# Differential attention with routed experts: own tokens as the first tile, score blocks of 4 heads by 32 tokens on half arrays

## What was changed

The input is laid out so that the own tokens are the first of the eight tiles of each core (the other seven follow in two transfers, of 3 and 4 tiles); the order of the keys within `xn_hi` is token-major over tiles. A score block is 32 own tokens by 4 heads, for each of 2 groups of heads, against (tb + 1) * 256 keys; a component is a contraction over 64 rows, component 0 on the lower half of the array's rows and component 1 on the upper, issued in turn. The root is the power alone, with no Newton step. 14 warming matmuls stand in place of 34, weights have 7 slots for 5 and all of `down_w` fits, up unit 0 comes in two transfers, tanh and the first product of a hidden unit take both halves in one instruction, the low part of `wk` is made by GpSimd, and all orders are new.

```diff
-SLOTS = 5
+SLOTS = 7
-WARM = 34
+WARM = 14
-BLOCKS = [[a] for a in range(NT - 1, 1, -1)] + [[1, 0]]
+BATCHES = [(0,), (1, 2, 3), (4, 5, 6, 7)]
+NORM = {0: "dve", 1: "act", 2: "act", 3: "pool", 4: "act", 5: "pool", 6: "act", 7: "pool"}
+STEPS = [[(3, 0)], [(3, 1)], [(2, 0)], [(2, 1)], [(1, 0), (1, 1)], [(0, 0), (0, 1)]]
...
     "pe": listed("""
-        x_transposed 0, own, queries, keys 0, x_transposed 1, up 0 0, logits, up 0 1, keys 1, values_in 0, values_in 1, scores 0 0, scores 0 1,
-        values_in 2, hidden_t 0, up 1 0, scores 1 0, up 1 1, values_in 3, scores 1 1, transpose 0 0, scores 2 0, up 2 0, down 0, transpose 0 1,
...
-        variance, up 8 1, down 7, hidden_t 8, spread, down 8, output 0, output 1
+        x_transposed 0, queries, up 0 0, up 0 1, x_transposed 1, x_transposed 2, x_transposed 3, x_transposed 4, x_transposed 5,
+        x_transposed 6, x_transposed 7, logits, keys 0 0, keys 0 1, keys 1 0, keys 1 1, up 1 0, up 1 1, scores 0, hidden_t 0, values_in 0,
+        values_in 1, up 2 0, up 2 1, hidden_t 1, scores 1, transpose 0 0, values_in 2, values_in 3, up 3 0, up 3 1, transpose 0 1, scores 2,
+        up 4 0, transpose 1 0, up 4 1, down 0, down 1, transpose 1 1, scores 3, hidden_t 2, up 5 0, up 5 1, transpose 2 0, down 2, transpose
+        2 1, transpose 3 0, scores 4, hidden_t 3, up 6 0, up 6 1, transpose 3 1, down 3, hidden_t 4, weighted_sum 0 0, weighted_sum 0 1,
+        hidden_t 5, scores 5, transpose 4 0, up 7 0, up 7 1, transpose 4 1, down 4, down 5, up 8 0, transpose 5 0, up 8 1, hidden_t 6,
+        weighted_sum 1 0, weighted_sum 1 1, hidden_t 7, variance, down 6, down 7, spread, hidden_t 8, output 0, output 1, down 8
     """),
...
         def _(sp):
-            tokens(0)
-            tokens(1)
-            sp.dma_start(xo_raw[:, :], xo).then_inc(d_xo, 16)
-            tokens(2)
-            tokens(3)
+            sp.dma_start(x0[:, :], x_own).then_inc(d_x[0], 16)
+            sp.dma_start(xn[:, 1:4], x_a).then_inc(d_x[1], 16)
+            sp.dma_start(xn[:, 4:8], x_b).then_inc(d_x[2], 16)
             sp.dma_start(wraw[:, 0], wq).then_inc(d_wq, 16)
...
-            def scores(s, c):
...
-                    if c == 0:
-                        pe.wait_ge(s_exp, 2 * (s - 1) + 1)
-                    else:
-                        pe.wait_ge(s_comb, s)
...
-                    for k0 in range(0, w, BANK):
-                        k1 = min(k0 + BANK, w)
-                        three(ps[:, base + k0:base + k1], hi, lo, k_hi[:, c, k0:k1], k_lo[:, c, k0:k1], True, k1 < w)
-
-                    last = nc.tensor.matmul(ps[:, base + w - P:base + w], ident_bf[:, :], mask_bf[:, :], start=False, stop=True)
-                last.then_inc(s_score, 1)
+            def scores(s):
...
+                    pe.wait_ge(s_comb, s)
+                pe.wait_ge(s_qb, 2 * (SETS.index(tb) + 1))
+                w = width(s)
+                for (cols, at, n), (tb, g) in zip(placed(s), STEPS[s]):
+                    for k0 in range(0, w, BANK):
+                        k1 = min(k0 + BANK, w)
+                        for t, (q, k) in enumerate(((qb_hi, k_hi), (qb_hi, k_lo), (qb_lo, k_hi))):
+                            for c in range(2):
+                                rows = slice(c * HALF, (c + 1) * HALF)
+                                base = 2 * c * BANK + at
+                                nc.tensor.matmul(ps[:, base + k0:base + k1], q[rows, tb, g].rearrange("p h t -> p (h t)"), k[rows, g, k0:k1],
+                                                 start=t == 0, stop=t == 2 and k1 < w)
+                    for c in range(2):
+                        rows = slice(c * HALF, (c + 1) * HALF)
+                        end = 2 * c * BANK + at + w
+                        last = nc.tensor.matmul(ps[:, end - 2 * P:end], masks_bf[rows, M_HOT:M_HOT + P], masks_bf[rows, M_ADD:M_ADD + 2 * P],
+                                                start=False, stop=True)
+                        if n == 2 * tb + STEPS[s][-1][1]:
+                            last.then_inc(s_score, 1)
...
-                newton(fac[:, 1], fac[:, 2], fac[:, 0])
-                t, root = (fac[:, n].rearrange("p (h o) -> p h o", o=1).to_broadcast([P, HEADS, DV]) for n in (2, 1))
-                nc.vector.scalar_tensor_tensor(f_rep[:, :, :].rearrange("p g (h d) -> p (g h) d", d=DV), t, 1.5, root, ALU.add, ALU.mult).then_inc(s_fac, 1)
+                nc.vector.tensor_copy(f_rep[:, :, :].rearrange("p g (h d) -> p (g h) d", d=DV),
+                                      fac[:, 1].rearrange("p (h o) -> p h o", o=1).to_broadcast([P, HEADS, DV])).then_inc(s_fac, 1)
...
-                nc.scalar.activation(th[:, e], bank(B_UP + e, INTER), ACT.Tanh, scale=0.5).then_inc(s_th, 1)
+                nc.scalar.activation(th[:, es[0]:es[-1] + 1], up_half(es, 0), ACT.Tanh, scale=0.5).then_inc(s_th, len(es))
...
+            def root(b):
+                some = slice(BATCHES[b][0], BATCHES[b][-1] + 1)
+                pool.wait_ge(s_var, b + 1)
+                pool.tensor_scalar(ln_t[:, 0, some], mv[:, some, 1], EPS, 1.0, ALU.add, ALU.mult).then_inc(s_plink, 1)
+                pool.wait_ge(s_plink, b + 2)
+                pool.tensor_tensor(out=ln_t[:, 1, some], in0=ln_t[:, 0, some], in1=power[:, 0:len(BATCHES[b])], op=ALU.pow).then_inc(s_root, 1)
```

More of the change, by code:

```diff
@@ L47, with batch_of, normed, act_batches @@
 BIG = 3.0e38
-C_ID, C_MASK, C_HM, C_DELTA, C_EARLY = 0, P, 2 * P, 2 * P + HEADS, 2 * P + HEADS + R
-C_MEAN, C_LATE = 0, HEADS // 2
-V_LAM, V_BIAS, V_G, V_ALL = 0, 4 * D, 4 * D + EXPERTS, 4 * D + EXPERTS + 1
-B_T, B_UP, B_ACC = 4, 5, 7
-OWN = NT // 2
-BLOCKS = [[a] for a in range(NT - 1, 1, -1)] + [[1, 0]]
[L59 to L67, removed]
+S_HM, S_ROWS, S_MEAN, S_DELTA = 0, HPG, 2 * HPG, 3 * HPG
+S_LAM = S_DELTA + TW
+S_BIAS = S_LAM + 4 * D
+S_G = S_BIAS + EXPERTS
+S_GATE = S_G + 1
+S_ALL = S_GATE + KH * EXPERTS
+M_HOT, M_ADD, M_ALL = 0, P, P + 2 * P
+B_T, B_UP, B_ACC = 4, 5, 7
+B_KEYS = {(0, 0): 4, (0, 1): 0, (1, 0): 1, (1, 1): 2}
+BATCHES = [(0,), (1, 2, 3), (4, 5, 6, 7)]
+NORM = {0: "dve", 1: "act", 2: "act", 3: "pool", 4: "act", 5: "pool", 6: "act", 7: "pool"}
+STEPS = [[(3, 0)], [(3, 1)], [(2, 0)], [(2, 1)], [(1, 0), (1, 1)], [(0, 0), (0, 1)]]
+def batch_of(i):
+    return next(b for b, tiles in enumerate(BATCHES) if i in tiles)
+def normed(i):
+    return sum(NORM[n] == NORM[i] for n in range(i + 1))
+def act_batches(b):
+    return sum(any(NORM[i] == "act" for i in BATCHES[n]) for n in range(b + 1))
+def width(s):
+    return (STEPS[s][0][0] + 1) * 2 * P
+def groups(s):
+    return (width(s) * len(STEPS[s])) // P // 4 + (width(s) * len(STEPS[s]) // P % 4 > 0)
+def blocks(s, grp):
+    if s == len(STEPS) - 1:
+        return [(2 * j + m, m, j) for j in range(2) for m in range(2)]
+    if len(STEPS[s]) == 2:
+        return [(j, grp, j) for j in range(width(s) // P)]
+    first = 4 * grp
+    return [(j - first, 0, j) for j in range(first, min(first + 4, width(s) // P))]
 def chunks(u):
@@ L76, in chunks @@
     return [(c, P) for c in range(a, b)]
[L79 to L89, removed]
+CHUNK0 = [sum(len(chunks(v)) for v in range(u)) for u in range(UNITS)]
+W2_AT = [n * P * E for n in CHUNK0]
+NCHUNKS = CHUNK0[-1] + 3
 def listed(text):
@@ L110 @@
[L110 to L113, removed]
@@ L117 @@
+        transpose 3 1, exponentials 4 1, hidden_t 4, split_up 8 0, tanh 6, hidden_t 5, split_up 8 1, transpose 4 0, exponentials 5 0, tanh
+        7, exponentials 5 1, transpose 4 1, tanh 8 0, transpose 5 0, hidden_t 6, tanh 8 1, hidden_t 7, hidden_t 8, wo_copy
     """),
     "dve": listed("""
-        wk_parts, normalise 0, moments 1, x_transposed 0, normalise 1, lambda_dots, queries, keys 0, x_transposed 1, hidden 0 0, lambda,
-        route_scores, keys 1, route_groups, hidden 0 1, maxima 0 0, route_experts, maxima 0 1, route_weights, maxima 1 0, combine 0, hidden 1 0,
@@ L121 @@
[L121 to L124, removed]
+        stats 0, normalise 0, stats 1, stats 2, root 1, lambda_dots, root 2, own, queries, hidden 0, x_transposed 0, x_transposed 1,
@@ new lines @@
+        route_scores, route_groups, keys 0 0, keys 0 1, keys 1 0, keys 1 1, route_experts, lambda, route_weights, maxima 0 0, maxima 0 1,
+        hidden 1, combine 0, hidden 2, maxima 1 0, maxima 1 1, combine 1, hidden 3, maxima 2 0, maxima 2 1, combine 2, hidden 4, maxima 3 0,
+        maxima 3 1, combine 3, hidden 5, maxima 4 0, maxima 4 1, combine 4, hidden 6, maxima 5 0, maxima 5 1, hidden 7, combine 5, l_eps,
+        heads_out 0, heads_out 1, squares, variance, hidden 8 0, hidden 8 1, factors, spread
@@ new lines, in three, with x_transposed @@
+            def three(out_ps, a_hi, a_lo, b_hi, b_lo, first, last):
+                nc.tensor.matmul(out_ps, a_hi, b_hi, start=first, stop=False)
+                nc.tensor.matmul(out_ps, a_hi, b_lo, start=False, stop=False)
+                return nc.tensor.matmul(out_ps, a_lo, b_hi, start=False, stop=last)
+            def x_transposed(i):
```

(136 more changed lines are left out.)

637 lines of the change are left out of this document (298 added, 339 removed).

## The computation

```python
xn = layernorm(x)                                   # (1024, 256)
# attention: 8 heads, each with two components of 16 dimensions, causal
q = (xn @ Wq).reshape(T, H, 2, D); k = (xn @ Wk).reshape(T, H, 2, D); v = (xn @ Wv).reshape(T, H, 2 * D)
a_c = softmax(where(causal, q[..., c, :] . k[..., c, :] * D ** -0.5, -inf))     # c = 0, 1
o = a_0 v - lam * a_1 v
o = o * rsqrt(mean(o * o) + 1e-5) * g * (1 - LAMBDA_INIT)
s = o @ Wo
# 16 experts of 176 hidden units, 4 chosen out of 2 of 4 groups, and a shared expert of 352
y = sum_e cw[:, e] * (silu(xn @ w1[e]) * (xn @ w3[e])) @ w2[e]
z = silu(xn @ sw1) * (xn @ sw3) @ sw2
out = x + s * silu(y + z)
```

## Where the time went without the edit

| | us |
|---|---|
| time, median of 2 runs | 91.7 (91.62 to 91.77) |
| profiled execution: its own time | 91.37 |
| its span (slowest core) | 89.6, other cores 87.6 to 88.5 |
| TensorE busy | 81.5 (91%) |
| VectorE busy | 57.9 (65%) |
| ScalarE busy | 49.3 (55%) |
| GpSimd busy | 42.6 (48%) |

### One profiled run, no edit

The page is one execution under the profiler, slowest core; times in us unless marked ns, Lnnn a source line. Parts: engine busy times, 40 slices in busy tenths (PEclk is TensorE's granted clock), DMA queues, the critical chain, the costliest instruction groups (busy, mean ns, idle before and its releaser), DMA issues.

```text
span 89.6 us, 1771 instructions; the slowest of 8 cores (87.6 to 89.6 us)
## 1 busy us (share of the span) xinstructions
PE 81.5 (91%) x643; PEld 66.6 (74%) x643; DVE 57.9 (65%) x154; ACT 49.3 (55%) x113; POOL 42.6 (48%) x37
## 2 busy tenths in 40 slices
PE   4999557999999999989999999899999999999950
PEld 1344146887789788959988997699899989898630
DVE  0036599948989998959819865565875374564450
ACT  2302047648663276974499889756846686331210
POOL 3020603000999998299161866802985448207000
PEclk9999996599999999999999999999999999999999
DMA  0799989999999500000077680395000000000001
GB/s 3 192 272 296 288 275 348 305 308 339 299 337 324 203 3 0 0 0 7 0 198 303 141 357 0 103 395 161 7 0 0 0 7 0 7 0 0 0 0 59
DMA packets 4727, 12.40 MB, mean 138 GB/s; under 512 B 912, under 2 KB 1392, under 8 KB 4720
## 3 DMA queue, kind: packets, MB, share of 16 engines
q1 hardware_dynamic: 4432, 11.89, 40.8%
q10 hardware_dynamic: 288, 0.41, 2.1%
HBM read 12.16 MB, written 0.13 MB: 137 GB/s over the span
## 4 chain that ended last, share of the span: by engine, by line
PE 72%; DVE 10%; DMA 7%; issue 3%; POOL 2%; ACT 1%; SPq 1%; DVEq 0%; ACTq 0%
PE ps L252 12%; PE ps L253 11%; PE ps L254 11%; PE ps L453 10%; DMA xo_raw<-xo 7%; PE ps L435 4%; PE ps L467 3%; PE ps L308 3%; PE ps L346 3%; PE ps L350 2%; DVE probs L769 2%; PE ps L444 2%; PE ps L331 2%; PE ps L382 2%; PE ps L354 2%
## 5 line engine op out<-in xcount | busy, mean ns | idle before, releaser
L840 POOL TENSOR_TENSOR up_lo<-up_w,up_hi 128x704 fp32r<-128x704 f32 x16 | 27.1, 1706 | 17.2 <-ACT up_hi L595 17.2
L713 DVE TENSOR_REDUCE negmax<-ps 128x1 f32<-128x1024 f32 (+7 forms) x16 | 11.8, 753 | 6.0 <-PE ps L407 6.0
L595 ACT ACTIVATE up_hi<-up_w 128x704 fp32r<-128x704 f32 x16 | 12.7, 797 | 1.6 <-PE ps L254 1.6
L453 PE MATMUL ps<-down_w,hid_t 128*128 128x256 f32 (+1 forms) x50 | 12.6, 385 | 0.0
L252 PE MATMUL ps<-up_hi,xo_hi 128*128 128x352 f32 x32 | 11.8, 368 | 0.0
L254 PE MATMUL ps<-up_hi,xo_lo 128*128 128x352 f32 x32 | 10.3, 323 | 0.0
L253 PE MATMUL ps<-up_lo,xo_hi 128*128 128x352 f32 x32 | 10.3, 322 | 0.0
L677 DVE SCALAR_TENSOR_TENSOR th<-th,ps 128x176 f32<-128x176 f32 x18 | 6.0, 332 | 6.7 <-ACT th L541 6.6
L367 PE MATMUL ps<-zeros 128*128 128x512 bf16 x34 | 8.9, 427 | 1.3 <-POOL zeros L820 1.3
L252 PE MATMUL ps<-k_hi,qb_hi 128*128 128x512 f32 (+3 forms) x24 | 9.2, 382 | 0.7 <-DVE probs L769 0.7
L453 PEld LDWEIGHTS ps<-down_w,hid_t 128*128 128x128 f32 (+1 forms) x50 | 8.9, 190 | 1.1 <-ACT hid_t L587 0.2
(11 more groups left out here) (126 smaller groups left out, 172.6 us busy)
## 6 DMA issues: line engine op xcount, KB each, us to landing
up_w<-w SPq DMA_DIRECT2D x9, 704.0 KB, 8.9
down_w<-w SPq DMA_DIRECT2D x6, 384.0 KB, 7.8
probs<-xk SPq DMA_DIRECT2D x4, 256.0 KB, 6.4
down_w<-w SPq DMA_DIRECT2D x3, 256.0 KB, 9.3
wraw<-wk ACTq DMA_DIRECT2D x1, 256.0 KB, 6.5
wraw<-wq SPq DMA_DIRECT2D x1, 256.0 KB, 7.7
wraw<-wv SPq DMA_DIRECT2D x1, 256.0 KB, 8.8
wraw<-wo SPq DMA_DIRECT2D x1, 256.0 KB, 13.4
```

What stands on the lines that cost most here:

```text
L453: last = nc.tensor.matmul(bank(B_ACC, E), hid_t[0:m, u % 2, n], down_w[0:m, u % SLOTS, n], start=u == 0 and n == 0, stop=m == LAST)
L595: nc.scalar.activation(up_hi[:, u % 2, kh], up_w[:, u % SLOTS, kh], ACT.Copy).then_inc(s_uphi, 1)
L713: last = nc.vector.tensor_reduce(negmax[:, a, c:c + 1], ps[:, base:base + (a + 1) * P], axis=X, op=ALU.max, negate=True)
L840: pool.tensor_tensor(out=up_lo[:, u % 2, kh], in0=up_w[:, u % SLOTS, kh], in1=up_hi[:, u % 2, kh].bitcast(F32), op=ALU.subtract).then_inc( ...
```

## Forecast, written ahead of the run

The prediction took TensorE's queue to bound the kernel, as long as the softmax chain, about as long, can follow. Scores, head, tail and stalls summed as 91.7 - 6.5 - 2.5 - 0.3 + 2 = 84.4 us, range 80 to 89.5 us.

## Measured

Slower: a run takes 1.4% more time than it did.

| | before | after |
|---|---|---|
| time, median | 91.51 us (10 runs) | 92.28 us (11 runs) |
| ratio, 95% interval | | 1.014 (1.008 to 1.020) |
| profiled execution: its own time, its span | 91.37, 89.6 us | 92.57, 90.5 us |
| TensorE, VectorE, ScalarE, GpSimd busy | 81.5, 57.9, 49.3, 42.6 us | 75.2, 53.9, 49.8, 42.2 us |

The account below looks back on a forecast made before the run.

Parts of the forecast that it names:

- The scores: Score matmuls on TensorE: if the two row halves of the array overlap, 14 us falls to 7.4 us, gain near 6.5 us.
- strongest way to the other side: Row halves run one after the other and every step exposes the serial softmax: about 93 us; slower was given 0.08.
- The head, "2 to 3 us": Start of the chain: own tile first, no batch of five, no Newton step; 2 to 3 us gained, 2.5 in the sum.
- The clock, "near 1 us": Head of the kernel: with fewer warming matmuls TensorE's clock may dip longer, at a cost near 1 us.
- The serial softmax, 2 us given back: Attention steps: scores wait for the previous step's combine; chain about as long as TensorE's queue, stalls take back some 2 us.
- The tail, 0.3 us gained: End of the kernel: the tail loses the Newton step, a gain of 0.3 us.

## Afterwards

### Why the prediction was wrong

The forecast was 84.4 us (80 to 89.5), faster with a chance of 0.84; it took 92.28 us, 1.4% slower than before by the ratio (1.014). **The main cause: the overlap of the half arrays gave nearly what was forecast, and TensorE lost it again, most of all in the first 35 us. There it waited 5.4 us for the queries' weights and 2.4 us for the low parts of the keys, and ran at half clock behind both waits. The second wait came from VectorE's small routing operations, which stood behind long GpSimd instructions.** Four of these GpSimd instructions take the low parts of the up weights of units 1 and 2. With them cut to 16 of 704 columns and nothing else changed but a clearing of their tile, the kernel took 88.53 us, ratio 0.978 to the kernel before where the change as it stands has 1.014. That is 3.3 us, of the 8.6 us that lie between the forecast (0.920 of the kernel before) and the result; the rest is read from traces.

- **The scores: right in mechanism and nearly in size.** The forecast had 14 us fall to 7.4 us if the halves overlap. They overlap, 0.23 us for a pair of 512 columns, and without the masks the scores fell from 14.2 to 7.8 us at full clock; with the masks, which grew by 0.5 us, by 5.8 us. With the overlap taken away by full-height matmuls of the same count the kernel took 99.41 us, ratio 1.103, 8 us more than the change. So the forecast's strongest way to the other side, halves in turn at about 93 us, was not what happened, though the time came near it; that is chance.
- **The head, "2 to 3 us": the step that failed.** The forecast read the old chain's 6.6 us transfer of the own tokens and took its end for a gain. The own tile was indeed transposed at 6.6 us. Then TensorE waited 5.4 us for wq, the queries' weights, fourth in their transfer queue, ran queries and unit 0's up product at half clock until 16.1 us, and came to the other tiles at 17.5 us, where the old kernel had the first four at 12.3 us. The keys began at 19.6 us, before at 15.7 us (over the eight cores at 16.7 to 19.6 us, before at 14.6 to 15.7 us), and the first scores at 29.7 us, before at 28.8 us. With wq put second in the queue the queries began 3.9 us sooner and the time stayed (ratio 1.016), since the next in line, up 0, waited 3.1 us for its weights.
- **The wait ahead of the first scores: not in the forecast at all.** TensorE stood 2.4 us for the low keys, which VectorE makes behind the routing. With the second part of the routing put behind the keys the scores began at 27.2 us, a wait of 3.4 us came ahead of the up product of unit 2, and the kernel took 93.73 us, ratio 1.034. Three routing operations on 16 columns lasted 4.2 us together beside GpSimd's long instructions, and 0.9 us with four of these cut short. The kernel before had such operations too (1.04, 0.70 and 1.64 us). The change put unit 1's up product ahead of the first scores, and two of GpSimd's 1.7 us instructions, those for that product, came to lie over the first two of the three; the third lay beside the low part of wv (1.3 us). The Trainium skill, page "SBUF — State Buffer", section "SBUF: two separate sides", states that GpSimd's instructions and some of VectorE's, those with two SBUF inputs among them, share one pair of ports, which the one that starts first holds for its whole instruction. The traces agree, as each long routing operation ends with a GpSimd instruction.
- **The clock, "near 1 us": under-sized, and absent from the sum.** The forecast names this cost and then adds 91.7 - 6.5 - 2.5 - 0.3 + 2 without it. Half clock ruled from 9.2 to 16.1 us and again from 29.7 to 33.1 us, once in or behind each idle stretch of TensorE. It cost 1.4 us in the first scores and their masks and 2.0 us in the queries and unit 0's up product, 3.4 us in all. In the kernel before it ruled from 14.3 to 17.7 us on the slowest core, for 1.4 us, and on no other core before the last 2 us. Warming less saved nothing: warming and waits together went from 13.7 to 16.6 us. No run put the 34 warming matmuls back into the changed kernel, so what the shorter warming itself cost is not shown.
- **The serial softmax, 2 us given back: a wait that never showed.** No TensorE row waits for a combine. With the maxima over a quarter of each row, 8 us less on VectorE, the kernel took 91.98 us, where the kernel before took 90.59 us in the same rounds: about as before that edit. The 1.8 us of late waits were for other things, an issue gap before the weighted sum's last columns and a copy of transposed rows.
- **The tail, 0.3 us gained: not seen.** The Newton step went from ahead of the last matmul, and what that alone gave no run shows. Behind the last matmul the kernel got longer, as the last down product now follows the output product, and the tanh and product behind it lie open: 4.0 us from the last matmul to the end, before 3.3 us.
- **Not counted.** 40 transposes in place of 36 and other TensorE work, with the half clock in the head, added 1.8 us.

Together, by the profiled cores: -4.5 us of scores (half clock in it), +1.8 us of other work, +2.9 us of waits and warming, +0.7 us behind the last matmul, +0.9 us in all. Of these, the overlap's worth is shown by a run, and so are the 3.3 us that GpSimd's long instructions cost (the 2.4 us wait and the half clock behind it). How the rest splits between transfers, list order and clock is read from traces only, and no run recovered it.

### What to carry to other kernels

A transfer or a dependency that leaves the chain is worth only the distance to the next wait: before counting an earlier start, walk the in-order lists forward and ask for each engine which operand comes next, and when. With every wait of TensorE count what runs at half clock behind it, here 3.4 us on top of 7.8 us of waits. Moving a slow operation to another place in a queue that is full moves the wait; making it short takes it away. And when VectorE's tiny operations show microseconds, look at what GpSimd runs beside them, and keep its long instructions off the stretch that the chain passes through.

### What the runs showed of the hardware

- Matmuls on the lower and the upper 64 rows overlap fully at 512 columns (0.23 us a pair, 0.46 us for two of full height), and they do so even when three of one half are issued before the first of the other: the pairs started together at 38.17 us. Interleaving in the program was not needed here.
- Three VectorE operations on 16 columns lasted 1.6, 1.4 and 1.2 us beside GpSimd instructions of 1.7, 1.7 and 1.3 us. With a GpSimd instruction of 0.22 us or none beside them the first two took 0.17 and 0.18 us, and beside one of 0.61 us the third took 0.54 us. A reciprocal between them kept its 0.25 us.
- With wq second and up 0 behind the first keys, TensorE's granted clock fell to 0.81 and stayed there until the last 2 us or so: on four of eight cores, from about 21 us, in one kernel's profile (98.71 us), and on all eight, from 22.5 to 25.7 us, in the other's (97.62 us, ratio 1.081). The Trainium skill, page "TensorE: Matmul & The Clock Gate", section "Seeing it yourself", states that a limiter takes a whole die to 13/16 of full clock once three of its cores run dense matmuls. The level agrees. The whole die does not: in the first of these kernels cores 0 and 1 kept full clock beside cores 2 and 3 of their die at 0.81. Why these two kernels met it and the others not stays open.
- Queries and unit 0's up product took 5.1 us, most of it at half of TensorE's clock, for 3.1 us at full clock, and the first scores with their masks took 1.4 us more at half clock than at full clock.
